# Sixteen groups per loop turn instead of four in two stages of a graph network kernel

## The diff under test

`pipeline` keeps groups of four as the unit in which buffers and semaphore counts go round, and lets a loop body hold any multiple of four groups. The loops of all five engines in the dst-ordered stage and of the four engines in the gather stage then hold sixteen. The straight part ahead of a loop is `most + 2 * unroll` groups, rounded up to a multiple of `unroll`, where `most` is the largest lag.

```diff
+LONG = 16
...
     def turn(k, u):
         for lag, stage in stages:
-            n, v = k + (u - lag) // unroll, (u - lag) % unroll
-            if isinstance(k, int) and not 0 <= unroll * n + v < count:
+            n, v = k * (unroll // 4) + (u - lag) // 4, (u - lag) % 4
+            if isinstance(k, int) and not 0 <= 4 * n + v < count:
                 continue
-            stage(unroll * n + v, v, n)
+            stage(4 * n + v, v, n)
...
-                        pipeline(sp, G, [(0, load)])
+                        pipeline(sp, G, [(0, load)], unroll=LONG)
...
-                        pipeline(pool, G, [(0, send)])
+                        pipeline(pool, G, [(0, send)], unroll=LONG)
...
                         pipeline(dve, G, [(0, local), (3, advance), (3, same_step), (0, invalid), (3, coarse),
-                                          (4, across_steps), (3, fine), (0, keys), (4, put), (0, onehot)])
+                                          (4, across_steps), (3, fine), (0, keys), (4, put), (0, onehot)], unroll=LONG)
...
-                        pipeline(pe, G, [(2, equal), (1, turn), (3, product), (3, count)])
+                        pipeline(pe, G, [(2, equal), (1, turn), (3, product), (3, count)], unroll=LONG)
...
-                        pipeline(act, G, [(4, rows), (1, turned)])
+                        pipeline(act, G, [(4, rows), (1, turned)], unroll=LONG)
...
-                        pipeline(pool, G, [(0, fetch)])
+                        pipeline(pool, G, [(0, fetch)], unroll=LONG)
...
-                        pipeline(dve, G, [(0, prepare), (2, onehot), (6, add)])
+                        pipeline(dve, G, [(0, prepare), (2, onehot), (6, add)], unroll=LONG)
...
-                        pipeline(pe, G, [(2, pre), (1, turn), (3, sums)])
+                        pipeline(pe, G, [(2, pre), (1, turn), (3, sums)], unroll=LONG)
...
-                        pipeline(act, G, [(2, gelu), (1, turned)])
+                        pipeline(act, G, [(2, gelu), (1, turned)], unroll=LONG)
```

## The computation

```python
# layer 0: node and edge terms, two relus, max over the edges of a source
msg = relu(msg_1[row] + msg_2[col] + msg_e)      # row = src, col = dst
msg = relu(msg @ W_net.T + b_net)
agg = segment_max(msg, row)
out = x @ W_o1.T + b_o1 + (agg @ W_o2.T + b_o2)
x = layernorm(x + out)
# layer 1: an MLP on the two ends of each edge, summed by dst
message = mlp2(concat(x[src], x[dst]))           # exact gelu between two products
aggregated = segment_sum(message, dst)
x = layernorm(x + x + mlp2(concat(x, aggregated)))
```

## Where the time went without the edit

| what | value |
|---|---|
| time, median of three runs | 3070.32 us |
| time of the profiled execution | 3071.36 us |
| its span | 3069.6 us |
| PE (TensorE) busy | 2685.7 us, 87% |
| DVE (VectorE) busy | 2051.5 us, 67% |
| POOL (GpSimd) busy | 1904.9 us, 62% |
| ACT (ScalarE) busy | 1034.6 us, 34% |

### One profiled run, no edit

The page is one execution under the profiler, slowest core; times in us unless marked ns, Lnnn a source line. Parts: engine busy times, 40 slices in busy tenths (PEclk is TensorE's granted clock), DMA queues, the critical chain, the costliest instruction groups (busy, mean ns, idle before and its releaser), DMA issues. The chain is left out here.

```text
span 3069.6 us, 91162 instructions
## 1 busy us (share of the span) xinstructions
PE 2685.7 (87%) x22735; PEld 2100.8 (68%) x22736; DVE 2051.5 (67%) x9831; ACT 1034.6 (34%) x2227; POOL 1904.9 (62%) x2586
## 2 busy tenths in 40 slices
PE   5869999999999999699999967788888888888876
PEld 5647777777777777477777755577777777777766
DVE  6868888888888888477777756344444444444437
ACT  6314444444443444244444433222222222222212
POOL 1017777777777777654444452677777777777750
PEclk8779999999999999799999988899999999999998
DMA  5012222222222222088888971222222222222251
GB/s 193 6 40 48 46 45 46 46 44 45 44 45 44 45 44 45 19 214 226 227 226 226 226 200 42 51 53 52 53 52 52 53 52 53 52 53 52 53 36 46
DMA packets 583654, 245.36 MB, mean 80 GB/s; under 512 B 506959, under 2 KB 554394, under 8 KB 583336
## 3 DMA queue, kind: packets, MB, share of 16 engines
q1 hardware_dynamic: 418304, 101.65, 16.2%
q0 software_dynamic: 54816, 95.47, 12.4%
q10 hardware_dynamic: 110472, 47.49, 5.4%
HBM read 151.83 MB, written 101.41 MB: 82 GB/s over the span
## 5 line engine op out<-in xcount | busy, mean ns | idle before, releaser
L933 POOL DMA_INDIRECT edge_in_src_order<-u,place x832 | 821.9, 988 | 281.0 <-issue 269.1
L1460 POOL DMA_INDIRECT a_rows<-src_table,idx x832 | 785.8, 945 | 312.9 <-issue 229.4
L1542 ACT ACTIVATE h<-ps_h 128x512 f32<-128x512 f32 x208 | 124.2, 597 | 829.9 <-PE ps_h L1514 829.9
L1509 PE MATMUL ps_h<-a_rows,ident 128*128 128x512 f32 x416 | 236.0, 649 | 191.1 <-DMA a_rows<-src_table,idx 191.1
L1149 POOL COPY m_s<-m 128x144 f32 x832 | 232.0, 322 | 247.0 <-PE ps_pre L1196 244.7
L1477 DVE TENSOR_TENSOR hsumT<-hsumT,ps_s 128x128 f32 x832 | 239.6, 288 | 189.6 <-issue 91.5
L1523 PE MATMUL ps_s<-ohd_f,h 128*128 128x128 f32 x1664 | 361.2, 307 | 0.0
L1172 DVE TENSOR_TENSOR_SCAN top<-same,top,ps_net 96x512 f32<-96x512 bf16 x207 | 264.1, 1276 | 98.0 <-PE ps_net L1203 97.8
L1485 DVE COPY idx<-src_s 128x4 int32 (+1 forms) x208 | 35.4, 171 | 393.4 <-DMA a_rows<-src_table,idx 390.2
L1514 PEld LDWEIGHTS ps_h<-bpart,dstT_b 128*128 128x128 f32 x1664 | 221.8, 194 | 101.7 <-issue 101.4
L992 DVE CUSTOM_DVE_ANT_0 junk<-ps_cnt,ohlo_a 128x128 bf16<-128x128 f32 x832 | 192.0, 286 | 137.9 <-PE ps_cnt L1042 123.4
(11 more groups left out here) (264 smaller groups left out, 5778.3 us busy)
## 6 DMA issues: line engine op xcount, KB each, us to landing
u_in<-edge_in_src_order SPq DMA_DIRECT2D x208, 192.0 KB, 3.3
running_max<-row ACTq DMA_DIRECT2D x208, 192.0 KB, 4.2
rowt<-src_row SPq DMA_DIRECT2D x208, 130.0 KB, 3.8
key_in<-edge_keys SPq DMA_DIRECT2D x832, 2.0 KB
attr_in<-edge_attributes SPq DMA_DIRECT2D x832, 8.0 KB
edge_in_src_order<-u,place POOLq DMA_INDIRECT x832
a_rows<-src_table,idx POOLq DMA_INDIRECT x832
edge_attributes<-in_edge_attr ACTq DMA_DIRECT2D x8, 784.0 KB, 14.6
```

The costliest lines, as they stand in the source:

```text
L933: pool.indirect_dma_start(u_d, bass.IndirectOffsetOnAxis(place[:, u, j:j + 1], 0), ur[:, u, j, :], None, bounds_check=POS - 1, oob_is_err= ...
L1460: pool.indirect_dma_start(a_rows[:, u, j, :], None, a_d, bass.IndirectOffsetOnAxis(idx[:, u, j:j + 1], 0)).then_inc(got[u], 16)
L1509: m.matmul(ps_h[k][:].rearrange("p j d -> p (j d)"), ident[:], a_rows[:, u].rearrange("p j d -> p (j d)"), start=True, stop=False, skip_gr ...
```

## Timing with the edit

Slower: a run takes 0.78% more time than it did.

The changed kernel takes 3095.62 us (median of 8 runs, 3089.44 to 3097.91) against 3072.31 us for the kernel before in the same comparison (8 runs): a ratio of 1.0078, 95% interval 1.0067 to 1.0089. It is slower by about 24 us. The page of its profiled execution (3096.0 us) has these lines; a queue line gives packets, MB and share, the last two lines give a group's count, busy us, mean ns of one, and the idle time before it.

A forecast was written before the change was run, and what follows sets the result against it. GpSimd was taken to pace the gather stage (4.97 us per group) and the dst-ordered stage (5.13, TensorE close at 5.06). Fewer turns gain 0 to 2 us, code loading adds likeliest about 3: predicted 3073 us, range 3061 to 3098.

The forecast's parts named there:

- the expected 0 to 10 us: Both changed stages: time that code loading for the longer loop bodies was expected to add, likeliest about 3 us.
- No gain from fewer turns: Both changed stages: removing 39 of TensorE's 49 loop turns in each gains about zero, 0 to 2 us.
- Bodies four times as long may not stay loaded: Loops of both stages: longer bodies may need code reloaded, VectorE and SyncE first; 0 to 10 us, likeliest about 3.
- the case against the forecast: Both stages: 10 remaining turns each pause the pacing engines, 50 us in all, 3120 us; slower by over 0.2% had 0.34.
- The reload of about 2.5 us: Remaining loop turns of both stages: estimated pause of the pacing engines per turn, 20 x 2.5 = 50 us.
- The slack: Dst-ordered stage: TensorE's 5.06 us per group against GpSimd's 5.13 leaves 1.1 us per sixteen groups; VectorE some 10 us.
- A pause under GpSimd in the gather stage disappears: Gather stage: a pause of 2 or 3 us is hidden under GpSimd's steady gathers and adds nothing.

## Looking back

### Why the prediction was right in range and short in size

**The main cause.** TensorE's loop in the dst-ordered stage, at sixteen groups, no longer stays loaded. At each of its nine turns TensorE stops for 2.07 to 2.66 us, and in every turn the instruction queue q8 loads 9 packets of code again, 0.15 MB. In the 6 us behind each stop the granted clock is on average 0.50 to 0.72, where it was 1.00. Together this lengthens the 18 groups concerned by 41.8 us, of which 20.2 us reach the end of the stage. With that loop alone at sixteen groups the kernel took 3084.74 us, 13 us over the kernel before by the ratio; with that loop alone put back to four it took 3077.7 us, and 16 of the 24 us of loss were gone (ratio 1.0026 in place of 1.0078). With all loops at eight groups no code was loaded between 400 and 1200 us and the time was that of before, 3069.93 us.

**The range: right, near its upper end.** The measured 3095.62 us lies in the forecast's 3061 to 3098 us. The outcome given the best chance, within 0.2% of before (0.52), did not come; slower by over 0.2% had 0.34. That the range held is in part luck, since the expected 0 to 10 us had no term for either of the two losses measured, 20.2 us behind TensorE's stops and 4.4 us of longer gathers.

**No gain from fewer turns: right.** The forecast was 0 to 2 us, because five successive groups of TensorE were equally far apart. Eight groups per turn, with less than half the turns and no reloading, gave a ratio of 0.9996 (0.9986 to 1.0006).

**Bodies four times as long may not stay loaded: right, but on the wrong engine.** The forecast named VectorE and SyncE first. VectorE does reload, and its pauses were covered: 3.1 to 3.6 us at nine turns of the gather stage, with GpSimd at its old pace. TensorE, the engine with least slack in the dst-ordered stage, was not named; only the case against the forecast had the pacing engines pause. This is the step that failed, and with it the size: 3 us forecast as likeliest, 0 to 10 expected, 24 measured.

**The reload of about 2.5 us: right in size, on fewer turns.** The case against the forecast was that each of the 20 remaining turns, ten per stage, pauses the pacing engines for a reload of about 2.5 us, 50 us in all. The 2.5 us had no measured row behind it. TensorE's stops were 2.07 to 2.66 us, but there were nine, all in the dst-ordered stage; in the gather stage neither GpSimd nor TensorE stopped. What that case lacked is the clock. TensorE had been granted 1.00 ahead of the first stop and 0.50 for some 6 us after it, and a turn cost TensorE about twice the stop: 41.8 us in all, against 21.5 us of idle time.

**The slack: right, but half of what there was.** The forecast gave TensorE 1.1 us per sixteen groups to lose for nothing, some 11 us in the stage. TensorE's groups took 5.06 us in the early stretch but 5.13 on average over the stage before, (1259.3 - 198.0) / 207; so of the 41.8 us its last group was 30.0 us late. It also stood further ahead of the scatters, which the forecast did not count: 34.3 us from its last transposes to the last scatter before, 23.7 after. That took up another 10 us.

**A pause under GpSimd in the gather stage disappears: right for the pauses, not for the stage.** GpSimd did not wait longer (312.8 us against 312.9), but its gathers took 950 ns in place of 945, 4.4 us in 832 of them. The forecast had no term for longer gathers. They were 950 ns again with TensorE's loop of the dst-ordered stage put back to four groups, and 945 or 946 ns in every kernel whose gather loops held four or eight. That code loading is what lengthens them is likely, since they recur at fixed places of the turn, but not shown.

The Trainium skill, Runtime: NRT & Kernel Launch, section Instruction fetch mechanics, says that a taken branch whose target is not in the window of code held at the time has to wait until it is fetched by DMA. The trace agrees, with 2.07 to 2.66 us at TensorE's turns. The same section gives this as one reason why kernels prefer full unrolling where possible. No kernel without loops was run here; a longer body that is still a loop was no step towards it, since four and eight groups turn back for nothing and sixteen cost 24 us.

Three things stay open. How much of the 41.8 us is the clock was read from the trace and not separated by a run. Which loop lengthens the gathers, GpSimd's own or another engine's, was not tried. Whether code loading lengthens scatters is unclear: they took 996 ns with TensorE's loop alone at sixteen groups and 995 with all the others at sixteen, but 990 with all of them together, against 988 before, and the first two profiles are of the slowest execution of their kernels.

### What to carry to other kernels

Before a loop body is lengthened, look whether its turns cost anything: equal distances between successive groups say that they do not, and an instruction queue that moves nothing in steady work says that the body stays loaded, which is worth keeping. Then ask of every engine whether the longer body still stays loaded, the pacing engine first: here sixteen groups did on TensorE in the gather stage, and did not in the dst-ordered stage. A stop of about two microseconds on TensorE can cost that engine more than its length. Here it was about twice as much, 41.8 us for 21.5 us of stops, and the granted clock fell behind each one; about half of that reached the end of the stage.

### What the runs showed that was not expected

- After a stop of 2.20 us TensorE's granted clock fell from 1.00 to 0.51 in the next 6.20 us, with TensorE's loop alone at sixteen groups.
- The straight code ahead of the loops, 48 groups on TensorE in place of 12, shows no loss: TensorE has no idle time between 300 and 500 us, a stretch that is mostly straight code, and it does 2233 matmuls from 198 to 441 us where it did 2227 before. Of the two, only the jump back cost time.
- The code of TensorE and that of the other engines came through different queues: from 400 to 1200 us q8 alone moved with TensorE's loop long, q14 alone with all the others long.
- In the gather stage the long gathers recur at the same two places of GpSimd's turn of 64, the 15th and the 63rd, in both kernels whose gather loops hold sixteen groups.
